# Layer 2's norm of x taken chunk by chunk in layer 1's feed-forward, and the starts and ends of several stages changed

## What was changed

1. Layer 1's feed-forward takes the statistics of x for each chunk behind its last addition (`bn_stats`, `bn_aggr` on VectorE), GpSimd makes the factor and the offset, and ScalarE writes the normed rows. The norm is gone from the stage of layer 2's inputs.
2. In that stage TensorE turns the normed rows first, and the products come in the order keys, queries, values instead of keys, values, queries; the heads' steps on VectorE and ScalarE are reordered accordingly.
3. The clearing of maxima and values and the masking of the first two blocks' keys move from the start of the 16-head attentions of layers 0 and 2 into the stages of their inputs.
4. Two of the four filler matmuls at the end of layer 1's attention are gone.
5. The four steps that make the rows for scattering the experts' results move from the end of the routing stage to the start of the experts' stage, in layers 2 and 3.
6. In layer 2's experts the root of the last chunk's variance is taken by ScalarE's square root, with a reciprocal and one Newton step on VectorE, instead of GpSimd's power.

The diff, without semaphore declarations, parameters that only follow, and the old place of the moved helpers:

```diff
--- before.py
+++ after.py
@@ -349,9 +349,23 @@
             sp.dma_start(b2[:], a["l2_b2"]).then_inc(s_w["b"], 16)
-        def zero_values(g):
-            return g.memset(kv[:, 4096:8192], 0.0)
+        def wide_values(i):
+            return kv[:, 3072 + i * 512:3072 + (i + 1) * 512]
+        def clear_maxima(gp):
+            return gp.memset(kv[:, 2560:3072], 0.0)
+        def clear_values(gp):
+            return gp.memset(kv[:, 3072:4096], 0.0)
+        def mark_values(gp, i):
+            return gp.memset(strided(wide_values(i)[:, 8:512], [(64, 8), (48, 2), (1, 1)]), 1.0)
+        def mask_block_keys(gp, keys, b):
+            by4 = kv[:, b % 2 * 512:(b % 2 + 1) * 512].rearrange("p (m j k) -> p m j k", m=2, j=2)
+            k_b = keys[:, :, b * P:(b + 1) * P].unsqueeze(2).broadcast_to([P, 2, 2, P])
+            m_b = mask4.rearrange("p (m j) -> p m j", m=2).unsqueeze(3).broadcast_to([P, 2, 2, P])
+            return gp.tensor_tensor(by4, k_b, m_b, ALU.mult)
         def l0_inputs():
@@ -380,8 +394,15 @@
                     g.memset(ones[:], 1.0)
                     g.memset(ones16[:], 1.0)
                     g.memset(stat[:, 5, :], -0.5).then_inc(s_const, 1)
-                    g.wait_ge(s_const, 1)
+                    clear_maxima(g)
+                    clear_values(g).then_inc(s_const, 1)
+                    g.wait_ge(s_const, 2)
+                    for i in range(2):
+                        mark_values(g, i)
                     norm.gpsimd(g)
+                    g.wait_ge(s_ev, 1)
+                    for b in range(2):
+                        mask_block_keys(g, k_ab, b)
                     g.wait_ge(s_tanh, 1)
                     g.tensor_scalar(b_row["l0o"], b_row["l0o"], tg["x", 0], None, ALU.mult).then_inc(s_bias, 1)
@@ -434,10 +455,10 @@
-            norm = Norm("l2")
-            s_xn, s_xt, s_xe, s_chain, s_bias, s_add = (
-                sem("normed"), sem("turned"), sem("turned_copied"), sem("vector_step"), sem("bias_row"),
+            s_xt, s_xe, s_chain, s_bias, s_add = (
+                sem("turned"), sem("turned_copied"), sem("vector_step"), sem("bias_row"),
                 sem("bias_added"))
+            s_keys = sem("keys_copied")
             s_k, s_kb, s_v, s_ve, s_q, s_qb = (sem("keys"), sem("keys_biased"), sem("values"), sem("values_copied"),
                                                sem("queries"), sem("queries_biased"))
             s_cent, s_sq, s_var, s_root, s_rows, s_t = (
@@ -474,20 +495,18 @@
                         return ins
                     for c in range(NC):
+                        transposes(pe, xn[:], 4 + c, c).then_inc(s_xt, 1)
+                    for c in range(NC):
                         if c == 3:
                             pe.wait_ge(s_bias, 2)
                         project(c, ctxT, "l2k", c).then_inc(s_k, 1)
                     for c in range(NC):
-                        project(4 + c, ctxT, "l2v", c).then_inc(s_v, 1)
-                    pe.wait_ge(s_kb, NC)
-                    busy(pe, 6, 3)
-                    for c in range(NC):
-                        pe.wait_ge(s_xn, c + 1)
-                        transposes(pe, xn[:], c, c).then_inc(s_xt, 1)
-                    pe.wait_ge(s_ve, NC)
-                    for c in range(NC):
                         pe.wait_ge(s_xe, c + 1)
                         project(4 + c, xT, "l2q", c).then_inc(s_q, 1)
+                    for c in range(NC):
+                        pe.wait_ge(s_kb, c + 1)
+                        project(c, ctxT, "l2v", c).then_inc(s_v, 1)
+                    pe.wait_ge(s_ve, NC)
                     busy(pe, 11, 3)
                     pe.wait_ge(s_rows[1], 1)
                     for c in range(NC):
@@ -539,13 +558,10 @@
                     v.wait_ge(s_bias, 1)
                     v.tensor_tensor(b_row["l2o"], b_row["l2o"], ps[3][:, 0:P], ALU.add).then_inc(s_bias, 1)
-                    norm.centre(v, ch, x[:], xn[:])
                     add_bias(1, 0, "l2k", s_k, s_kb)
-                    norm.variance(v, ch, 1e-5)
                     centre(1)
-                    norm.scale(v, ch, xn[:], xn[:], ready=s_xn)
+                    add_bias(0, 4, "l2q", s_q, s_qb)
                     variance(1)
-                    add_bias(0, 4, "l2q", s_q, s_qb)
                     centre(0)
                     scale(1)
                     variance(0)
@@ -553,14 +569,21 @@
                 @block.gpsimd
                 def _(g):
-                    norm.gpsimd(g)
-                    g.wait_ge(s_xn, 1)
                     g.wait_ge(s_bias, 2)
                     g.tensor_scalar(b_row["l2o"], b_row["l2o"], tg["x", 2], None, ALU.mult).then_inc(s_add, 1)
                     g.wait_ge(s_add, 1)
                     g.tensor_tensor(x[:], x[:], over(b_row["l2o"], NB), ALU.add)
                     g.wait_ge(s_w["att3"], 16 * 4)
                     g.tensor_scalar(l3q, l3q, 0.125, None, ALU.mult)
+                    g.wait_ge(s_t[1], NC)
+                    clear_maxima(g)
+                    clear_values(g).then_inc(s_add, 1)
+                    g.wait_ge(s_add, 2)
+                    for i in range(2):
+                        mark_values(g, i)
+                    g.wait_ge(s_keys, 2)
+                    for b in range(2):
+                        mask_block_keys(g, k_ab, b)
                 @block.scalar
                 def _(s):
@@ -575,18 +598,19 @@
                     def turned(i, first_bank, dst, g_, b_):
                         for c in range(NC):
                             s.wait_ge(s_t[i], c + 1)
-                            s.activation(dst[:, c * CH:(c + 1) * CH], ps[first_bank + c][:], ACT.Identity,
-                                         scale=col[g_], bias=col[b_])
-                    norm.scalar(s, xn[:])
+                            ins = s.activation(dst[:, c * CH:(c + 1) * CH], ps[first_bank + c][:], ACT.Identity,
+                                               scale=col[g_], bias=col[b_])
+                            if i and c == 0:
+                                ins.then_inc(s_keys, 1)
+                    for c in range(NC):
+                        s.wait_ge(s_xt, c + 1)
+                        s.activation(xT[:, c * CH:(c + 1) * CH], ps[4 + c][:], ACT.Copy).then_inc(s_xe, 1)
+                    square(1)
                     for c in range(NC):
                         s.wait_ge(s_v, c + 1)
-                        s.activation(part(v_tok, c), ps[4 + c][:].rearrange("p (t d) -> p t d", t=TPC), ACT.Copy)\
+                        s.activation(part(v_tok, c), ps[c][:].rearrange("p (t d) -> p t d", t=TPC), ACT.Copy)\
                             .then_inc(s_ve, 1)
-                    square(1)
-                    for c in range(NC):
-                        s.wait_ge(s_xt, c + 1)
-                        s.activation(xT[:, c * CH:(c + 1) * CH], ps[c][:], ACT.Copy).then_inc(s_xe, 1)
                     square_root(1)
                     square(0)
                     turned(1, 0, k_ab[:, 0, :], "l2k_ga", "l2k_ba")
@@ -600,24 +624,6 @@
                     "experts": ctxT.rearrange("p (b d) -> p b d", b=NB)}
         EPS, RMS_EPS = 1e-5, 1e-6
...
         def attention16(keys, values, out_w, gate, scale, rms=None):
...
@@ -646,7 +652,7 @@
             mx = [kv[:, 2560 + i * 256:2560 + (i + 1) * 256] for i in range(2)]
             vp = [wide_values(i) for i in range(2)]
-            ahead = 0 if rms is None else 2
+            ahead = 2
             prob = [work[:, i * 2048:(i + 1) * 2048] for i in range(2)]
             rc = tiny[:, 0:16]
             normed, normed_T = ([pt[:, k, i * P:(i + 1) * P] for i in range(2)] for k in range(2))
@@ -668,13 +674,6 @@
             with nc.Block() as block:
                 @block.gpsimd
                 def _(gp):
-                    if not ahead:
-                        clear_maxima(gp).then_inc(s_zero, 1)
-                        clear_values(gp).then_inc(s_wide, 1)
-                        gp.wait_ge(s_wide, 1)
-                        for i in range(2):
-                            mark_values(gp, i).then_inc(s_wide, 1)
                     def mask_keys(b):
                         if b >= 2:
                             gp.wait_ge(s_s, 2 * (b - 2) + 2)
...
@@ -818,7 +815,7 @@
                         if has(i - 1):
                             products(i - 1, 1)
-                    if ahead:
+                    if rms is not None:
                         busy(pe, 3, pv_bank)
                     steps(step)
                     busy(pe, 3, 0)
...
@@ -1228,17 +1221,17 @@
                     ch.link(v.scalar_tensor_tensor(out=at, in0=tokens, scalar=float(P), in1=at,
                                                    op0=ALU.subtract, op1=ALU.add))
                     ch.link(v.tensor_scalar(token_of[:, 0:n], at, 0.0, None, ALU.max))
-                return tokens
-        def place_results(v, ch, n, choices, tokens):
+        def place_results(v, ch, n, choices):
```

(90 more changed lines are left out.)

## The computation

```python
x = x + tanh(g_xattn[0]) * L0_xattn(ctx, ctx, layernorm(x))    # 16 heads of 8
x = x + tanh(g_ffn[0])   * L0_ffn(layernorm(x))                # best 1 of 8 experts, and a shared one
x = x + tanh(g_xattn[1]) * L1_xattn(ctx, layernorm(x), mask)   # 8 heads of 64
x = x + tanh(g_ffn[1])   * L1_ffn(layernorm(x))                # quantised weights and activations
x = x + tanh(g_xattn[2]) * L2_xattn(layernorm(x), ctx)
x = x + tanh(g_ffn[2])   * L2_ffn(layernorm(x))                # best 2 of 8 experts, low-rank terms
x = x + tanh(g_xattn[3]) * L3_xattn(layernorm(x), ctx, ctx)
x = x + tanh(g_ffn[3])   * L3_ffn(layernorm(x))                # attention, then best 2 of 8 experts

def L1_ffn(x):
    hidden = gelu(quantize_a16(x) @ q8(W_in) + b_in)
    return quantize_a16(hidden) @ q8(W_out) + b_out            # one scale for the whole hidden tensor

def L2_xattn(x, y):                                            # x is normed, y is the context
    q = (x @ Wq.T + bq).reshape(B, N, 16, 8)
    k, v = split((y @ Wkv.T + bkv))
    q = layernorm8(q, q_gamma, q_beta) * 8 ** -0.5             # over the 8 features of each head
    k = layernorm8(k, k_gamma, k_beta)
    return softmax(q @ k.T) @ v @ Wproj.T + bproj
```

## Baseline

| | before |
|---|---|
| time, median of 3 | 1268.47 us (1267.99 to 1278.28) |
| profiled execution: its time, span | 1276.75 us, 1274.7 us |
| granted TensorE clock, mean | 0.933 of full speed |
| TensorE matmuls busy | 1090.1 us (86%) |
| VectorE busy | 779.2 us (61%) |
| ScalarE busy | 557.3 us (44%) |
| GpSimd busy | 631.6 us (50%) |

### Profiler output for the unedited kernel

How to read it: one execution, slowest core, us unless ns; L and a number is a source line. 1 busy time by engine, 2 the same in 40 slices (tenths; PEclk the granted TensorE clock), 3 DMA queues, 4 the chain that set the end, 5 groups by cost and what they waited for, 6 DMA issues and landing times. The chain is left out here.

```text
span 1274.7 us, 24889 instructions
## 1 busy us (share of the span) xinstructions
PE 1090.1 (86%) x8714; PEld 726.9 (57%) x8714; DVE 779.2 (61%) x1875; ACT 557.3 (44%) x1630; POOL 631.6 (50%) x768
## 2 busy tenths in 40 slices
PE   5899889579999979879998887878978999988783
PEld 3466545367787746635664444435656877755352
DVE  4586534656777767857848344547845767654623
ACT  4354334144554533334541544115645667761152
POOL 3467254534665660414750677515745676650374
PEclk9999789689999989999998899979988999997897
DMA  9200123100000000400010311300000000000113
GB/s 320 82 3 2 46 39 64 50 1 1 2 2 1 2 1 1 141 1 2 2 34 1 106 52 51 90 1 2 2 2 1 2 2 2 2 1 1 52 51 96
DMA packets 34695, 41.84 MB, mean 33 GB/s; under 512 B 3624, under 2 KB 28464, under 8 KB 33760
## 3 DMA queue, kind: packets, MB, share of 16 engines
q1 hardware_dynamic: 29056, 27.73, 7.0%
q0 software_dynamic: 5376, 11.02, 3.5%
q10 hardware_dynamic: 144, 1.50, 0.3%
HBM read 30.28 MB, written 9.96 MB: 32 GB/s over the span
## 5 line engine op out<-in xcount | busy, mean ns | idle before, releaser
L320 PE MATMUL bank<-small 128*128 128x512 f32 x278 | 145.1, 673 | 14.1 <-PEq L1340 9.0
L921 ACT ACTIVATE work<-bank 128x1024 f32<-128x1024 f32 x96 | 98.3, 1024 | 123.3 <-PE bank L741 123.3
L836 DVE TENSOR_REDUCE kv<-bank 128x8 f32<-128x1024 f32 x96 | 117.0, 1224 | 56.6 <-PE bank L732 56.6
L1620 POOL DMA_INDIRECT oT_s<-token_rows,token_of x88 | 87.5, 995 | 128.0 <-POOLq L1340 90.7
L732 PE MATMUL bank<-kv,qT 32*128 32x512 f32 x384 | 106.5, 658 | 7.0 <-POOL kv L619 7.0
L320 PEld LDWEIGHTS bank<-small 128*128 128x128 f32 x278 | 57.7, 217 | 81.2 <-issue 80.2
L689 POOL TENSOR_TENSOR kv<-kv,small 128x512 f32<-128x512 f32 x48 | 50.1, 1044 | 104.8 <-DVE kv L844 104.8
L2314 POOL TENSOR_TENSOR work<-work,tiny 128x512 f32<-128x512 f32 x64 | 66.1, 1043 | 72.4 <-DVE tiny L2168 72.4
L2719 ACT ACTIVATE work<-bank,tiny 128x128 f32<-128x128 f32 x256 | 92.1, 430 | 13.7 <-DVE tiny L2649 13.7
L2782 POOL TENSOR_TENSOR kv<-arena_b 128x640 f32<-128x640 f32 x32 | 48.7, 1544 | 76.9 <-DVE arena_b L2638 76.9
L1793 ACT ACTIVATE oT_s<-bank 128x128 f32<-128x128 f32 x88 | 24.4, 277 | 115.0 <-PE bank L1713 114.3
(11 more groups left out here) (408 smaller groups left out, 2816.8 us busy)
## 6 DMA issues: line engine op xcount, KB each, us to landing
arena_a<-in_l_w_dram SPq DMA_DIRECT2D x2, 1024.0 KB, 11.0
work<-in_l_rows_dram SPq DMA_DIRECT2D x1, 2048.0 KB, 9.3
kv<-sorted_y SPq DMA_DIRECT2D x8, 256.0 KB, 4.3
sorted_y<-kv SPq DMA_DIRECT2D x6, 256.0 KB, 2.3
small<-in_small_dram ACTq DMA_DIRECT2D x1, 1468.5 KB, 7.0
oT_s<-token_rows,token_of POOLq DMA_INDIRECT x88, 2.6
two_T<-in_ctxT_dram SPq DMA_DIRECT2D x1, 1024.0 KB, 11.9
arena_a<-in_l_gate_dram SPq DMA_DIRECT2D x1, 1024.0 KB, 9.2
```

Of the source, the lines that this page charges most:

```text
L320: pe.matmul(ps[bank][:], ident, wsq[:, 0:4, :].rearrange("p n d -> p (n d)"), start=True, stop=True)
L836: v.tensor_reduce(at, banks[:, 2 * h:2 * h + 2, :].rearrange("p g (j k) -> p g j k", j=4), AX_X, ALU.max, negate=True).then_inc(s_mx, 1)
L921: s.activation(prob[b % 2][:, h * 1024:(h + 1) * 1024], banks[:, 4:6, :].rearrange("p g k -> p (g k)"), ACT.Exp, scale=scale)\
L1620: g.indirect_dma_start(tile_in[:, j % GROUP, :], None, token_rows[layer], bass.IndirectOffsetOnAxis(ap=token_of[:, j:j + 1], axis=0))\
```

## Timing with the edit

Change in run time: -1.3%.

The changed kernel takes 1257.12 us (median of 4 runs, 1256.46 to 1260.17), the kernel before 1270.01 us beside it: 12.9 us less. The ratio estimated from all the timed runs is 0.9872, 95% interval 0.9838 to 0.9907; the two medians by themselves give 0.9899, which lies inside it. So the gain is 12.9 us by the medians and 16 by the ratio, and not known more closely. Beside another set of runs, on one chip with the kernel before at 1273.71 us, it took 1259.62 us, ratio 0.9902 (0.9871 to 0.9933). The two ratios lie on both sides of 1% faster. The profiled executions lie 19.2 us apart (1274.7 and 1255.5 us), more than the medians, so part of what the two traces differ by is not the change.

What follows compares the result with a forecast made beforehand. Each layer's inputs were taken as one VectorE, ScalarE and TensorE chain between barriers, where only steps ending a stage count. Terms -1 -7 -2.5 -1.6 +1 = -11 took 1268.5 to 1257.5 us, range 1250 to 1266.

Steps and rivals of the forecast that it cites:

- 3 for each wait: Starts of layers 0 and 2's 16-head attentions: moving GpSimd's clearing and masking into slack gains about 3 us each.
- 1 for each warmer start: Same two attention starts: a warmer TensorE clock gains perhaps 1 us each.
- 1 us of gain: Layer 1 to 2, norm moved: layer 2's inputs start later but end about 1 us earlier than before.
- who pays: Layer 1 to 2: 2.58 us less VectorE scaling almost eaten by layer 2's later start and two hand-overs.
- two groups of 1.5 us: Layer 1's feed-forward: two groups of chunk statistics, 1.5 us estimated per chunk, delay the last products by about 2.4 us.
- GpSimd's addition of the bias to x: Layer 2's inputs: GpSimd's x addition moves to where it disturbs less, saving "something", no size given.
- The filler: End of layer 1's attention: without 3.40 us of filler matmuls, GpSimd ends the stage about 2.5 us earlier.
- the strongest way to the other side: Low TensorE clock: layer 2's inputs cost 8 us more, layer 1 costs 6, total 1271 us.
- The root: Layer 2's tail: the new reciprocal root adds about 1 us of VectorE steps.
- The rows for scattering: Routing of layers 2 and 3: four small VectorE steps leave the chain, gaining about 0.8 us each.
- 0.36 against 0.60: Whole kernel: chance 0.36 of being faster by over 1%, 0.60 of staying within 1%.

## Afterwards

### Why the sum came out right, and which of its terms did not

The main cause of the 12.9 us gained is the clearing and key masking of GpSimd, moved from the start of the 16-head attentions of layers 0 and 2 into the stages ahead. With this alone undone the kernel took 1267.3 us, ratio 0.9944 to the kernel before instead of 0.9872 and 0.9902, and the two attention stages took 97.1 and 97.2 us instead of 92.6 to 94.7. TensorE had waited 3.20 and 3.82 us for GpSimd before the first scores, and waits 0.30 now. By the means over all traces the move is worth 3.2 + 4.0 = 7.2 us. The forecast had 7: 3 for each wait and 1 for each warmer start. Both parts are there. The waits shrank by 2.9 and 3.5 us, and the granted clock over the first matmuls is 1.00 where it was 0.70 and 0.66. The second group of scores shows wait and clock together. Layer 0 before and after, then layer 2 before and after:

```profile
40.61 1.99 PE L732 MATMUL bank<-kv,qT 32*128 32x512 f32 x8
36.06 1.99 PE L729 MATMUL bank<-kv,qT 32*128 32x512 f32 x8
574.98 1.99 PE L732 MATMUL bank<-kv,qT 32*128 32x512 f32 x8
562.80 1.99 PE L729 MATMUL bank<-kv,qT 32*128 32x512 f32 x8
```

Against the starts of their stages (32.7, 32.0, 566.4, 558.7 us) these come 3.9 and 4.5 us earlier, about 1 us more than the waits alone. The stage lengths keep 3.2 and 4.0 of it in the mean; why not all is not shown.

The norm of x, the largest edit, gives next to nothing: on the kernel before, this move and the new order of products alone gave a ratio of 1.0002 (0.9978 to 1.0026), and taking them out of the changed kernel alone made the two stages 1.3 us longer (95.5 instead of 94.2). The following numbers are of the move alone. Layer 1's feed-forward went from 41.0 to 46.8 us and layer 2's inputs from 52.5 to 46.6. The forecast had 1 us of gain. It held where it said who pays. The last addition came 2.6 us later against the products' start (forecast: two groups of 1.5 us, put at 2.4 though they make 3.0), since each chunk's 1.5 us of statistics stand on VectorE, whose quantised chunk the last products need. Behind the last addition come statistics, power, offset and scaling on three engines, 3.1 us longer than before, while TensorE idles 3.43 us. So the one stage pays 5.8 us for the 5.9 that the other saves. One term inside layer 2's inputs was left unsized in the forecast, GpSimd's addition of the bias to x, which moves to where it disturbs less. In the kernel before, a scaling of the variance on VectorE took 2.31 us while GpSimd made that addition, and it takes 0.29 in the changed kernel, where the addition comes earlier.

```profile
532.06 4.59 POOL L561 TENSOR_TENSOR x<-x,small 128x2048 f32<-128x2048 f32 x1
...
534.49 2.31 DVE L523 TENSOR_SCALAR work<-work 128x256 f32<-128x256 f32 x1
```

The scaling ended at 536.80 us, just behind GpSimd's end at 536.65. A reduction on VectorE that ran beside the same addition, from 532.19, took 2.27 us, as elsewhere (2.29), so not every VectorE instruction is held up. The Trainium skill, "SBUF — State Buffer", section "SBUF: two separate sides", says that the two engines share a port pair as an exclusive lock, which VectorE needs in its two-port modes, or with two inputs in SBUF while GpSimd reads SBUF: who starts first holds it for the whole instruction, and the other blocks. This pair of rows agrees; which mode the scaling ran in no row shows.

Three terms missed.

The filler. The forecast gave 2.5 us of gain for two filler matmuls less at the end of layer 1's attention, and named a low clock behind them only as the strongest way to the other side. The gain at that place is there: from TensorE's last turn to the barrier it takes 1.2 us in the traces without them and 3.8 with them, 2.6 us less. But so is the low clock. In the changed kernel the granted clock stayed at 0.50 (1.2 GHz) through the start of the feed-forward, its own fillers took 3.61 us instead of 1.88, and they stand ahead of the first products. The first product came 5.9 us behind the barrier instead of 3.5. With the two fillers back the feed-forward took 46.7 us instead of 49.2, and the kernel's ratio was 0.9877 against 0.9872 and 0.9902. So the feed-forward gives the 2.5 us back almost whole. With the norm moved, part of it returns a stage later: with the fillers back layer 2's inputs took 46.7 us, with a mean granted clock of 0.75 at their end, and 45.0 in the changed kernel, with 1.00. From layer 1's last turn to the end of layer 2's inputs, norm and fillers together are worth about 2.0 us (97.4 before, 95.2 to 95.5 in three traces with both; the one with the masks at the start has 96.8), against 3.5 in the forecast. Why the clock at the end of layer 2's inputs follows an edit nearly 90 us ahead of it is not shown. The Trainium skill, "TensorE: Matmul & The Clock Gate", section "The HAM clock gate (the "warmup" mystery)", has the two levels, 1.2 and 2.4 GHz; the records agree, with 3.61 and 1.88 us for the same four matmuls at a granted 0.50 and 1.00.

The root. The forecast charged 1 us for the new reciprocal root (ScalarE's square root and VectorE's five steps in place of GpSimd's power) at the end of layer 2's experts, as if VectorE's chain ended the stage. The last record of work on that chain, on ScalarE, ended at 839.43. But the next stage's first record came only at 843.35: GpSimd's drain, the record with which it waits for its work to finish, begins with its last power, takes 7.7 us, and ended the stage.

```profile
L1614 POOLq DRAIN  x1: 7686/7686/7686, 835.4 to 835.4; - x1
...
L1614 ACTq DRAIN  x1: 614/614/614, 838.8 to 838.8; - x1
...
L1614 ACTq EVENT_SEMAPHORE  x1: 17/17/17, 843.3 to 843.3; - x1
```

Those rows are of the kernel before. With one power less the drain begins with the third chunk's, at 816.31, ends at 824.0 and is hidden, and the chain that ends on ScalarE ends the stage. That chain is longer by more than the five steps. In the changed kernel the variance is ready at 821.82, but ScalarE takes the square root only behind a copy of the third chunk that stands ahead of it in its program:

```profile
821.65 0.17 DVE L1912 TENSOR_SCALAR rstd<-moments 128x4 f32<-128x4 f32 x1
823.58 0.60 ACT L1830 ACTIVATE qT<-bank 128x512 f32<-128x512 f32 x1 [4.95 <-PE bank L312]
824.08 0.20 ACT L1828 ACTIVATE less_mean<-rstd 128x4 f32<-128x4 f32 x1
824.31 0.18 DVE L1920 RECIPROCAL rstd<-less_mean 128x4 f32<-128x4 f32 x1 [1.47 <-ACT less_mean L1828]
827.65 0.60 ACT L1830 ACTIVATE qT<-bank 128x512 f32<-128x512 f32 x1 [3.37 <-PE bank L312]
```

From the start of that variance step (835.19 before, 821.65 after) the last copy ended after 4.2 us and ends after 6.6: 2.4 us more, of which the five steps are 1.0. The barrier came after 8.1 us and comes after 6.8, since the drain is out of the way. The result is 1.3 us less, not 1 more; with the power alone put back it was 8.1 us again, and the stage took 141.5 us instead of 140.3.

The rows for scattering. The forecast had 0.8 us in layers 2 and 3 each for the four steps taken from the end of the routing. In layer 2 it went from 37.5 to 36.7 us, as forecast, and four of the six traces without the steps have this; the other two have 38.0 and 39.8. In layer 3 two executions of the changed kernel gave 43.7 and 45.0 us against 44.5, so it does not show there. No run has these steps alone.

By these measures the sum is -2.0 (norm and fillers) - 7.2 (masks) - 0.8 (rows in layer 2) - 1.3 (root) = -11.3 us. The two timed ratios give 12.5 to 16 us, with intervals that reach down to 8.5 (0.9933), so the sum lies inside. What lies between is not settled: it may be scatter, since stages that the change leaves alone move by 1 to 4 us between executions of one program. That the forecast of 11 came out so near is in part luck. Its misses cancel: 1.5 us too much for norm and fillers and 0.8 for the rows of layer 3, against 2.3 too little for the root, where it had a loss of 1 and there is a gain of 1.3. Whether the change is worth more than 1%, for which the forecast gave 0.36 against 0.60 for less, the two ratios leave open.

### What to carry to other kernels

Look at the first records behind each barrier. Work that only needs buffers or results of the stage ahead, and that TensorE waits for at a stage's start, was worth its whole wait here when it moved into slack; work that moved from one stage's critical engine to that of the stage before was worth next to nothing, though it was the largest edit. Find what ends a stage by the drains and event semaphores at its barrier, not by the last record of work, and before a filler is removed see what clock the next stage's first matmuls will have. Before a step is put on another engine, see what stands ahead of it in that engine's program.

### What was not expected of the hardware

- GpSimd's drain at the end of the experts' stages, in which it had issued indirect DMAs, took 7.69 us (layer 2), 5.18 (layer 3) and 4.42 (layer 0) in the kernel before. A drain record also covers the engine's last instruction, so what counts is how far it runs beyond that one: 6.6, 4.0 and 3.4 us. In every other stage in which GpSimd works it ends within 0.1 us of GpSimd's last record, also where the record is as long (7.52 us in layer 2's inputs, over an addition and a scaling). That the DMAs are the reason is argued from this alone.
- GpSimd's power on 128x4 took 2.47 us where it met VectorE's quantising steps and 1.04 where it did not; it ended with VectorE's second step (499.20) to 0.04 us. It was off the critical path. The reason is not shown. Timeline of the changed kernel:

```profile
496.77 2.47 POOL L2518 TENSOR_TENSOR rstd<-rstd,stat 128x4 f32<-128x4 f32 x1 [32.49 <-DVE rstd L2491]
497.91 1.29 DVE L2389 TENSOR_SCALAR kv<-kv,tiny 128x2048 f32<-128x2048 int32 x1
```
